# The tail of a fused transformer block: other shares of rounding, other spare products, and a copy moved ahead of the mean

## What was changed

The scale is taken from the mean after VectorE's copy of the transposes, not before it. VectorE rounds units 32, 36, 40 (pairs) and unit 46, and it works by a fixed list, `RRCCCRCCCRCC`: two roundings, three clamps, one rounding, and so on; ScalarE rounds pairs 34, 38, 42, 44 and both halves of unit 47. A rounding is no longer followed at once by the wait for itself. The output scale is computed in two steps, the second on ScalarE. The spare products are now 18 ahead of the mean, 30 ahead of block 0 and 10 ahead of block 12, and read xqT in place of hqT. The diff is cut: left out are the tile views of units 46 and 47, the new semaphores, the helpers that pick a unit's view, and three lists that stay as they are.

```diff
@@ -87,16 +87,16 @@
 DOWN_BEFORE = [64, 64, 66, 71, 71, 71, 71, 71, 71, 71, 71, 71, 71, 71, 71, 71]
 
-ACT_ROUNDS = {'scores2': 11, 'keys22': 15, 'scores3': 17, 'own': 28, 'lkT': 29, 'ssq': 30, 'output': 31, 'gated1': 36}
+ACT_ROUNDS = {'scores2': 11, 'keys22': 15, 'scores3': 17, 'own': 28, 'lkT': 29, 'ssq': 30, 'output': 31, 'gated1': 32}
 MEAN_SUM = {'merged1': 0, 'rots': 1, 'hqb': 2}
-MEAN_TAKE = {'max2': 0, 'rots': 1, 'hqb': 2}
+MEAN_TAKE = {'max2': 0, 'rots': 1, 'hqT': 2}
 MEAN_MATMUL = {'weights20': 0, 'q1': 1, 'thq': 2}
 MEAN_BANK = (6, 3, 0)
 MEAN_BLOCK = min(int(point[-2]) for point in MEAN_MATMUL if MEAN_MATMUL[point] == 0)
 
-ROUNDED_ON_DVE = ((0, 3, 6, 7, 9, 11, 14), (0, 1, 9, 10, 14, 15), (0, 2, 4))
+ROUNDED_ON_DVE = ((0, 3, 6, 7, 9, 11, 14), (0, 1, 9, 10, 14, 15), (0, 4, 8, 14))
 SUMMED_ON_DVE = ((1, 4, 5, 12, 13), (0, 2, 3, 4, 5, 13, 15), (0, 1, 2, 7, 13, 14, 15))
 
 
@@ -117,12 +117,17 @@
 WO_CHUNKS = [0, 1, 4, 5, 2, 3, 6, 7]
 
 
-SPARE_PRODUCTS = {0: 14, 4: 10, 8: 10}
-HALVES_ON_ACT = (False, True, True, True)
+DOWN_ON_DVE = [*"RRCCCRCCCRCC"]
+
+
+SPARE_BEFORE_MEAN = 18
+SPARE_PRODUCTS = {0: 30, 12: 10}
 
 
 def width(r):
 
+    if r >= PAIRED:
+        return 1
     return 2 if r % 2 == 0 else 0
 
 
...
@@ -481,19 +494,14 @@
                 done["abs"] = max(done["abs"], upto)
 
             def round_weights(upto):
-                for r in range(done["round"], min(upto, PAIRED)):
+                for r in range(done["round"], min(upto, NF - 1)):
                     if not width(r) or not rounds_on_act(r):
                         continue
                     m = r // NG
 
                     act.wait_ge(scales, m + 1)
-                    nc.scalar.activation(w16_2[r], raw_of(r), ACT.Copy, scale=wscale[:, m:m + 1]).then_inc(round_act, 1)
+                    nc.scalar.activation(w16_of(r), raw_of(r), ACT.Copy, scale=wscale[:, m:m + 1]).then_inc(round_act, 1)
                 done["round"] = max(done["round"], upto)
-
-            def round_halves():
-
-                for src, dst in halves(True):
-                    nc.scalar.activation(dst, src, ACT.Copy, scale=wscale[:, 2:3]).then_inc(half_act, 1)
 
             def weights_at(point):
 
@@ -619,7 +627,11 @@
             nc.scalar.copy(hqT[:, 0:8, :].rearrange("p c t -> p (c t)"), ps[:, 3, :].bitcast(BF16)).then_inc(hqT_act, 1)
             sum_abs(NF)
             round_weights(NF)
-            round_halves()
+            for h in range(2):
+                nc.scalar.activation(w16[NF - 1][:, half(h), :], raw_of(NF - 1)[:, half(h), :], ACT.Copy,
+                                     scale=wscale[:, 2:3]).then_inc(half_act, 1)
+            act.wait_ge(isy_done, 1)
+            nc.scalar.activation(yscale[:], isx[:], ACT.Copy, scale=wmean[:, 2:3]).then_inc(yscale_done, 1)
 
             act.wait_ge(y_done, 1)
             act.dma_start(out[:, 512:E], xd[OWN:P, :]).then_inc(out_landed, 16)
@@ -665,36 +677,46 @@
                 nc.vector.reciprocal(wscale[:, m:m + 1], wmean[:, m:m + 1]).then_inc(scales, 1)
 
             def make_ternary(upto):
-                for r in range(done["round"], min(upto, PAIRED)):
+                for r in range(done["round"], min(upto, DOWN)):
                     if not width(r):
                         continue
                     m, n = divmod(r, NG)
                     scale = wscale[:, m:m + 1]
-                    clamp = {"saturate": False} if r < DOWN else {}
                     if n == 0:
 
                         dve.wait_ge(scales, m + 1)
                     if rounds_on_act(r):
                         dve.wait_ge(round_act, acts_upto(r))
                     else:
-                        link(nc.vector.tensor_scalar(w16_2[r], raw_of(r), scale, 1.0, ALU.mult, ALU.min))
-                    if n % 8 and r < DOWN:
+                        link(nc.vector.tensor_scalar(w16_of(r), raw_of(r), scale, 1.0, ALU.mult, ALU.min))
+                    if n % 8:
 
                         dve.wait_ge(ternary, r - n % 8 + (1 if n % 8 < 4 else 2))
-                    nc.vector.tensor_scalar(tern2[r], w16_2[r], -1.0, 1.0, ALU.max, ALU.min, **clamp).then_inc(ternary, width(r))
+                    nc.vector.tensor_scalar(tern2[r], w16_2[r], -1.0, 1.0, ALU.max, ALU.min,
+                                            saturate=False).then_inc(ternary, width(r))
                 done["round"] = max(done["round"], upto)
 
-            def ternary_halves():
-                for src, dst in halves(False):
-                    link(nc.vector.tensor_scalar(dst, src, wscale[:, 2:3], 1.0, ALU.mult, ALU.min))
-                for f in (PAIRED, PAIRED + 1):
-                    for h in range(2):
-                        n = 2 * (f - PAIRED) + h
-                        if HALVES_ON_ACT[n]:
-                            dve.wait_ge(half_act, sum(HALVES_ON_ACT[:n + 1]))
-                        q = slice(2 * h, 2 * h + 2)
-                        nc.vector.tensor_scalar(tern[f][:, q, :], w16[f][:, q, :], -1.0, 1.0,
-                                                ALU.max, ALU.min).then_inc(half_ternary, 1)
+            def make_down():
+
+                units = [r for r in range(DOWN, NF - 1) if width(r)]
+                rounds, clamps = iter([r for r in units if not rounds_on_act(r)]), iter(units)
+                for step in DOWN_ON_DVE:
+                    if step == "R":
+                        r = next(rounds)
+                        nc.vector.tensor_scalar(w16_of(r), raw_of(r), wscale[:, 2:3], 1.0,
+                                                ALU.mult, ALU.min).then_inc(round_dve, 1)
+                    else:
+                        r = next(clamps)
+                        if rounds_on_act(r):
+                            dve.wait_ge(round_act, acts_upto(r))
+                        else:
+                            dve.wait_ge(round_dve, own_upto(r))
+                        to = tern2[r] if width(r) == 2 else tern[r]
+                        nc.vector.tensor_scalar(to, w16_of(r), -1.0, 1.0, ALU.max, ALU.min).then_inc(ternary, width(r))
+                for h in range(2):
+                    dve.wait_ge(half_act, h + 1)
+                    nc.vector.tensor_scalar(tern[NF - 1][:, half(h), :], w16[NF - 1][:, half(h), :], -1.0, 1.0,
+                                            ALU.max, ALU.min).then_inc(half_ternary, 1)
 
             def weights_at(point):
 
@@ -938,11 +960,13 @@
             dve.wait_ge(thq_done, 2)
             nc.vector.tensor_copy(hqT[:, 8:16, :].rearrange("p c t -> p (c t)"), ps[:, 4, :].bitcast(BF16)).then_inc(hqT_dve, 1)
 
+            make_ternary(DOWN)
+            nc.vector.tensor_scalar(isx[:], amax[:, 1:2], 1.0 / 127.0, None, ALU.mult).then_inc(isy_done, 1)
             weights_at("hqT")
-            link(nc.vector.tensor_scalar(yscale[:], amax[:, 1:2], 1.0 / 127.0, wmean[:, 2:3], ALU.mult, ALU.mult))
-            make_ternary(NF)
-            ternary_halves()
-
+            dve.wait_ge(scales, 3)
+            make_down()
+
+            dve.wait_ge(yscale_done, 1)
             dve.wait_ge(down_done, 1)
             nc.vector.scalar_tensor_tensor(xd[:], ps[:, 2, :], yscale[:], xd[:], ALU.mult, ALU.add).then_inc(y_done, 1)
 
@@ -1232,6 +1256,11 @@
             ins.then_inc(txq_done, 1)
             pe.wait_ge(xqT_done, 1)
 
+            def spare_products(count):
+
+                for _ in range(count):
+                    nc.tensor.matmul(ps[0:OWN, 6, :], xqT[:, 0, :], xqT[:].rearrange("p c t -> p (c t)"), start=True, stop=True)
+
             def hidden_products(first, b, ic, done):
                 for c in range(EB):
                     f = first + 4 * ic + c // 2
@@ -1263,23 +1292,21 @@
                     j = 8 * m + c
                     ins = nc.tensor.transpose(ps[:, 3 + m, :].bitcast(BF16)[:, c * P:(c + 1) * P], hqb[:, j * P:(j + 1) * P], identb[:])
                 ins.then_inc(thq_done, 1)
+            spare_products(SPARE_BEFORE_MEAN)
             mean_at("thq")
             pe.wait_ge(hqT_act, 1)
             pe.wait_ge(hqT_dve, 1)
 
             for ib in range(I // P):
                 f = DOWN + ib // 2
-                for _ in range(SPARE_PRODUCTS.get(ib, 0)):
-
-                    nc.tensor.matmul(ps[0:OWN, 6, :], hqT[:, 0, 0:OWN], hqT[:, 0:4, :].rearrange("p c t -> p (c t)"),
-                                     start=True, stop=True)
-                if f < PAIRED:
+                spare_products(SPARE_PRODUCTS.get(ib, 0))
+                if f < NF - 1:
                     pe.wait_ge(ternary, f + 1)
                 else:
-                    pe.wait_ge(half_ternary, ib - 2 * (PAIRED - DOWN) + 1)
+                    pe.wait_ge(half_ternary, ib % 2 + 1)
                 t, j = divmod(ib, IH // P)
                 for h in range(2):
-                    weights = tern[f][:, ib % 2, 512 * h:512 * h + 512] if f < PAIRED else tern[f][:, 2 * (ib % 2) + h, :]
```

(21 more changed lines are left out.)

## What the kernel has to compute

```python
x = x + cross_attention(layernorm(x), ctx)
x = x + linear_attention(layernorm(x))
x = x + ffn(layernorm(x))

def weight_quant(w):
    s = 1.0 / clip(mean(abs(w)), EPS)          # one mean over the whole matrix
    return clip(round(w * s), -1, 1) / s       # ternary weights
def activation_quant(x):
    s = 127 / clip(max(abs(x), axis=-1), EPS)
    return clip(round(x * s), -128, 127) / s
def ffn(x):                                     # 1024 -> 4096 -> 1024
    h = silu(bit_linear(x, w_gate)) * bit_linear(x, w_up)
    h = rms_norm(h, ln_weight)
    return bit_linear(h, w_down)
```

## Baseline

| what | us |
|---|---|
| median of the timed runs | 307.89 |
| the profiled execution, time | 305.35 |
| its span on the slowest core (core 0) | 303.6 |
| spans of all cores | 297.0 to 303.6 |
| busy on core 0: TensorE, VectorE, ScalarE | 245.5, 174.3, 147.1 |
| mean granted clock: cores 0, 1; 2, 3; 4 to 7 | 0.838, 0.832; 0.900, 0.899; 0.832 to 0.836 |
| ScalarE rounds four pairs (L490), then three halves (L496) | 279.49 to 293.91; 3.21 |

### One profiled run, no edit

How to read it: one execution, slowest core, us unless ns; L and a number is a source line. 1 busy time by engine, 2 the same in 40 slices (tenths; PEclk the granted TensorE clock), 3 DMA queues, 4 the chain that set the end, 5 groups by cost and what they waited for, 6 DMA issues and landing times.

```text
span 303.6 us, 2425 instructions; the slowest of 8 cores (297.0 to 303.6 us)
## 1 busy us (share of the span) xinstructions
PE 245.5 (81%) x878; PEld 117.2 (39%) x878; DVE 174.3 (57%) x193; ACT 147.1 (48%) x159; POOL 5.4 (2%) x17
## 2 busy tenths in 40 slices
PE   0977998895999292397989899899999989913994
PEld 0733443542554040353433343234653234412441
DVE  4200240273125359798928463699944683768993
ACT  1200403753145349755120399599001258985991
POOL 2000000000000000000000100000000000000000
PEclk9999899999999879589888888888688858855687
DMA  7999999999999998999999999999999999990001
GB/s 210 304 327 349 339 334 340 342 323 336 346 339 342 330 334 281 313 322 347 341 350 337 349 350 339 301 334 337 345 317 308 331 353 339 311 285 4 0 2 35
DMA packets 18046, 89.77 MB, mean 296 GB/s; under 512 B 2025, under 2 KB 2153, under 8 KB 12018
## 3 DMA queue, kind: packets, MB, share of 16 engines
q1 hardware_dynamic: 17648, 88.74, 88.5%
q10 hardware_dynamic: 386, 0.87, 0.9%
HBM read 89.34 MB, written 0.26 MB: 295 GB/s over the span
## 4 chain that ended last, share of the span: by engine, by line
PE 45%; DMA 28%; ACT 14%; DVE 10%; issue 2%; SPq 1%; DVEq 0%; ACTq 0%
DMA ring<-wx 19%; PE ps L970 16%; ACT w_pair L490 11%; DMA ring<-ctx 9%; PE ps L1241 5%; PE ps L1274 4%; DVE scalars L642 3%; PE ps L1212 3%; PE ps L1054 3%; PE ps L1283 3%; PE ps L1015 3%; DVE tern_pair L684 1%; PE ps L1169 1%; ACT junk L470 1%; PE ps L1151 1%
## 5 line engine op out<-in xcount | busy, mean ns | idle before, releaser
L970 PE MATMUL ps<-ring,xT 128*128 128x512 f32 x152 | 79.5, 674 | 15.4 <-DMA ring<-wx 14.7
L470 ACT ACTIVATE junk<-ffn_pair 128x2048 fp8e4<-128x2048 f32 x29 | 55.3, 1909 | 27.8 <-DMA ffn_pair<-wf 26.5
L490 ACT ACTIVATE w_pair<-ffn_pair,scalars 128x4096 int16<-128x4096 f32 x14 | 50.9, 3699 | 9.9 <-DVE scalars L665 9.9
L970 PEld LDWEIGHTS ps<-ring,xT 128*128 128x128 f32 x152 | 30.9, 212 | 57.3 <-issue 41.7
L684 DVE TENSOR_SCALAR tern_pair<-w_pair 128x4096 fp8e4<-128x4096 int16 (+1 forms) x23 | 44.5, 1965 | 1.4 <-DVE w_pair L680 0.5
L642 DVE TENSOR_REDUCE scalars<-ffn_pair 128x1 f32<-128x2048 f32 x17 | 38.6, 2279 | 10.9 <-DMA ffn_pair<-wf 10.8
L1015 PE MATMUL ps<-keysT,qT 128*128 128x512 f32 x64 | 30.8, 639 | 0.0
L512 ACT COPY keysT<-ps 128x512 f32<-128x512 f32 x15 | 8.8, 585 | 34.4 <-PE ps L990 34.1
L739 DVE COPY keysT<-ps 128x512 f32<-128x512 f32 x15 | 10.4, 690 | 26.0 <-PE ps L990 25.9
L990 PE MATMUL ps<-ident,ring 128*128 128x128 f32 x120 | 18.1, 303 | 8.2 <-DMA ring<-ctx 8.2
L1033 PE MATMUL ps<-ring,pT 128*128 128x512 f32 x48 | 23.8, 619 | 0.1
(11 more groups left out here) (163 smaller groups left out, 202.8 us busy)
## 6 DMA issues: line engine op xcount, KB each, us to landing
ffn_pair<-wf SPq DMA_DIRECT2D x46, 1024.0 KB, 15.1
ring<-wl SPq DMA_DIRECT2D x32, 512.0 KB, 9.3
ring<-wx SPq DMA_DIRECT2D x24, 512.0 KB, 17.7
ring<-ctx SPq DMA_DIRECT2D x15, 512.0 KB, 11.7
ffn_raw<-wf SPq DMA_DIRECT2D x1, 1024.0 KB, 18.1
ffn_raw<-wf SPq DMA_DIRECT2D x2, 512.0 KB, 20.3
x<-x_in SPq DMA_DIRECT2D x1, 512.0 KB, 3.6
sc<-mask SPq DMA_DIRECT2D x1, 512.0 KB, 13.4
```

The lines of the kernel that those rows point to most:

```text
L470: nc.scalar.activation(junk[:], raw[f], ACT.Abs, accum_out=absacc[:, f:f + 1], saturate=False).then_inc(abs_act, 1)
L490: nc.scalar.activation(w16_2[r], raw_of(r), ACT.Copy, scale=wscale[:, m:m + 1]).then_inc(round_act, 1)
L970: ins = nc.tensor.matmul(ps[:, b + h, :], lhs[:, c, :], ring[SLOT[units[c]]][:, 512 * h:512 * h + 512], start=(c == 0), stop=(stop and c = ...
```

## Expected

TensorE was taken to bound the profiled core, VectorE the cores at full clock. A mean 2 us late, mostly given back on VectorE, left TensorE ending at 299.7 against 299.5; forecast 307.9 us, range 306.8 to 309.0.

## On the chip

Change in run time: +0.75%.

| | us |
|---|---|
| before, median of 15 runs | 307.84 |
| changed, median of 15 runs | 309.83 (308.17 to 311.77) |
| ratio to before | 1.0075, 95% interval 1.0048 to 1.0101 |
| profiled execution of the changed kernel, time and span | 308.91; 307.1 |
| spans of its cores | 298.0 to 307.1 |

The medians are of all runs, the ratios of the runs in the faster of two states that executions fall into, so the two can differ a little.

A forecast was written before the change was run, and what follows sets the result against it.

The forecast's parts named there:

- the delay: On TensorE ahead of the mean product: 18 spare products take 6 us, so the mean starts near 280.4, 2 us late.
- what gives it back: On VectorE: a mean of 0.3 instead of 0.58 us and the moved copy return most of the late start.
- the transposes' activity brings the rise forward: On TensorE: the clock may rise some 3 us after the 18 spare products start, thanks to the transposes before them.
- What the rest of the change saves: On VectorE, with the mean where it was: the clamps would end some 0.9 us earlier, 0.67 us of copy being removed.
- The stretch from first rounding to last clamp: VectorE's work in the tail: 17.55 us becomes about 17.2, with half a unit more to round and a little less waiting.
- gains and losses cancel: At the kernel's end: TensorE ends at 299.7 against 299.5; at full clock VectorE's end moves about +0.5 us at most.
- 298.2 against 297.75: End of VectorE's last clamp on the profiled core: near 298.2 after the change, 297.75 before it.
- the slowest core's case: Profiled core's tail at clock 0.81: TensorE sets the end, 40 spares and 32 pairs taking 19.1 us, to 299.7.
- the way to a faster time: A full clock in the tail, where TensorE no longer bounds: 306.8 us; chance 0.31 of faster by over 0.2%.

## Review

### Why the prediction was wrong: the delay was seen, what gives it back was taken too large

**The cause.** The kernel became slower because 18 spare products, whose result nobody reads, stand on TensorE ahead of the small product that makes the mean. They took 5.85 us on core 0, while the sums that the mean needs are ready about 4 us after the transposes end. So the mean product started 1.57 to 2.16 us after the start of VectorE's last sum, where it had started 0.22 us after it, and neither VectorE nor ScalarE may round a unit of w_down before it. On one chip, where the kernel before took 309.0 us, the changed kernel without the 18 took 307.64 us, and the kernel before with nothing but the 18 put in took 310.71. On another chip the changed kernel took 312.52 us with 36 of them and 308.33 with 18.

The Trainium skill (TensorE: Matmul & The Clock Gate, Step-by-step: what each phase is for) says that only weight loads are pulled ahead and that the products themselves keep program order. The trace agrees: the mean product, ready at 282.3, starts at 284.08, when the last spare has gone in.

**The delay: seen, and 0.3 us too large.** The prediction put the mean product about 2 us late, the 18 products taking 6 us because the clock rises some 3 us into them. They took 5.47 to 6.05 us over the eight cores (5.85 on core 0, with the rise 3.7 us in), and the mean product was 1.35 to 1.94 us late, 1.61 on average. That the transposes' activity brings the rise forward, as the prediction supposed, wasn't tested.

The Trainium skill (the same page, Wait — 56ns, not 53.3ns?) gives 426.7 ns from start to start of a product of 512 columns at 1.2 GHz and 215.7 ns at 2.4 GHz. The trace agrees: at full clock 30 of them fill the 6.3 us from 284.40 to 290.70, 0.21 us each.

**What the rest of the change saves: right.** The prediction had the clamps (the step after each rounding) end 0.9 us earlier if the mean stayed where it was. In the changed kernel without the early spares the last clamp ended 18.54 us after the start of the last sum on core 5, in the kernel before 19.49: 0.95 us. Of this the copy moved into the wait is worth 1.95 - 1.24 = 0.7 us, from the last sum to VectorE's first rounding. The stretch from first rounding to last clamp, predicted to fall from 17.55 to 17.2 us, measured 302.19 - 284.89 = 17.30.

**A term left out.** From the end of the last clamp to the final addition 0.81 us pass in the changed kernel, 0.50 before on the cores at full clock. The clamp of the last pair ends only 1.3 us ahead of the last one (300.9 and 302.2 on core 0); before it was 2.1 us, as core 5 shows, its timeline of VectorE:

```profile
284.62 5.77 DVE L684 TENSOR_SCALAR tern_pair<-w_pair 128x4096 bf16<-128x4096 int16 x5
290.30 0.75 DVE L689 TENSOR_SCALAR w<-ffn_raw,scalars 128x1024 int16<-128x1024 f32 x1
291.08 1.43 DVE L696 TENSOR_SCALAR tern<-w 128x1024 bf16<-128x1024 int16 x4
293.02 0.75 DVE L947 SCALAR_TENSOR_TENSOR xd<-ps,scalars,xd 128x512 f32<-128x512 f32 x1 [0.51 <-PE ps L1283]
```

In the changed kernel TensorE has 16 products left from 300.97 on and runs them without a gap to 302.9, so the last ones queue behind the others. This ate 0.3 us of the gain. The changed kernel without the early spares has the same 0.81 us on core 5, so it comes with the new order of work on VectorE and not with the delay.

**The step that failed.** The prediction let gains and losses cancel: on cores at full clock the end was to move by at most 0.5 us, and on the slowest core, bound by TensorE at a granted clock of 0.81, by 0.2 us. On the eight cores of the changed kernel, all at full clock in the tail, the final addition came 0.5 to 1.1 us later than on the full-clock cores of before, 0.75 us on average. The terms: the mean 1.61 us late, less 0.2 for a mean product of 0.38 in place of 0.58 us, less 0.7 for the copy, less 0.25 for the shorter stretch of VectorE, plus the 0.3 us behind the last clamp. So 0.86 us of the delay were given back, where the prediction's sum gave back about 1.5 us of 1.92. The last clamp itself ended 0.45 us later on average (19.94 against 19.49 us), as the prediction had it for VectorE (298.2 against 297.75); what it put at nothing is the queue behind that clamp.

And the slowest core's case did not stand for the runs. The prediction started from core 0 of before, where TensorE at 0.81 set the end and the tail took 21.25 us. In the profiled execution of the changed kernel all eight cores waited for VectorE in the tail, as six of eight did before. A full clock there was named as the way to a faster time; it does shorten that one core's tail (20.87 us changed), but against the full-clock cores' 20.0 us VectorE's delay counts in full.

These two steps are what the traces show to be wrong, and they are not the whole miss. With 0.75 us more the predicted sum would give 308.6 us, inside the stated range of 306.8 to 309.0; measured were 309.83.

**What stays open.** The tail of the changed kernel is 0.75 us, or 0.24%, longer than that of the six full-clock cores of before. The first comparison gave 0.75% with a lower bound of 0.48%, and 1.99 us between the medians, 1.2 us more than the tail explains; the same two kernels on another chip gave 0.33% (-0.09% to 0.76%), near the tail's 0.2% there. Whether the first one has a part that lies ahead of the last sum, or is scatter between comparisons, wasn't settled. Without the early spares the tail is 0.6 to 0.7 us shorter than on the full-clock cores of before, 0.2%, and the kernel measured 0.6% faster, again more than the tail. The cores of before that were at 0.81 in the tail (21.2 us) may explain that, but it wasn't shown. So the direction and the cause are shown by experiment, the size of the first comparison is not. The changed kernel itself wasn't run on the chip on which the spares were taken out; there each kernel is compared with the kernel before alone.

### What to carry to other kernels

A filler product (a spare product run to keep TensorE's clock up) was free here only where the engine would have idled: count the idle time ahead of the next product that anything waits for, price the fillers at the low clock, and put no more in than fit. A small product that releases two other engines belongs ahead of all fillers. And where the engine that the fillers warm is not the one that sets the end, ask first what the full clock can buy. Here a low clock at the start of the products cost 0.1 us on most cores: the tail took 19.34 to 19.38 us with no early fillers and 19.23 us where fitted fillers had kept the clock up. The most that it cost was 0.4 us, on one core (19.62 us).

### What the runs showed of the hardware

In the changed kernel with its 18 early fillers split, 8 ahead of the transposes and 10 behind them, the clock did not do the same on all cores of one execution. The transposes took 1.23 to 1.28 us on cores 1, 4 and 5, 1.73 us on core 6, and 1.88 or 1.89 us on the other four, as without fillers ahead. The 10 fillers behind them took 2.35 us, at full clock, on cores 1 to 6 (2.39 and 3.07 us on cores 0 and 7), and the mean product 0.38 us on seven cores.

Behind the mean product the clock stayed at 1.00 on five cores, where 28 recorded fillers took 6.2 us; TensorE had idled 0.98 to 2.10 us ahead of the mean product there. On cores 1, 4 and 5 it had idled 2.31 to 2.81 us, and the clock fell to 0.50 again: the 28 took 9.10 us on core 1 and 7.89 us on the other two. Of these three only core 1 had a longer tail, 19.62 in place of 19.24 us.
